# Embedding look-up and MLP on one core: eight fields instead of six looked up by one-hot matmuls, gathers ordered by field, turns on VectorE

**Profiler page.** How to read it: one execution, slowest core, us unless ns; L and a number is a source line. 1 busy time by engine, 2 the same in 40 slices (tenths; PEclk the granted TensorE clock), 3 DMA queues, 4 the chain that set the end, 5 groups by cost and what they waited for, 6 DMA issues and landing times.

```text
span 414.6 us, 5558 instructions
## 1 busy us (share of the span) xinstructions
PE 370.2 (89%) x2120; PEld 306.5 (74%) x2120; DVE 247.9 (60%) x251; ACT 110.2 (27%) x269; POOL 307.0 (74%) x330
## 2 busy tenths in 40 slices
PE   2894899999999999999999999999999999982662
PEld 1313788888788887888878988789888888862652
DVE  4003656577566787588857888667887678704000
ACT  0632123223132332233322333222333223301011
POOL 6777777777777777777777777777777777777771
PEclk9999999999599998899978999779999799985555
DMA  6039953329633368523696235872433323233231
GB/s 150 7 77 342 372 181 28 28 26 286 211 45 30 24 145 267 130 27 28 125 254 162 28 27 126 237 181 25 28 29 25 27 27 27 28 25 27 26 26 12
DMA packets 35004, 40.16 MB, mean 97 GB/s; under 512 B 10067, under 2 KB 29073, under 8 KB 34211
## 3 DMA queue, kind: packets, MB, share of 16 engines
q0 software_dynamic: 10240, 10.51, 25.8%
q1 hardware_dynamic: 20323, 29.04, 20.6%
q10 hardware_dynamic: 4416, 0.27, 0.6%
HBM read 39.71 MB, written 0.08 MB: 96 GB/s over the span
## 4 chain that ended last, share of the span: by engine, by line
PE 73%; DMA 9%; POOL 8%; issue 4%; ACTq 3%; DVE 1%; ACT 1%; POOLq 0%; DVEq 0%
PE looked_ps L592 36%; PE shared_ps L576 15%; PE tableT_ps L562 8%; POOL emb L288 8%; PE hidden_ps L629 6%; PE shared_ps L621 5%; DMA emb<-in_L_rec_tables,row_index 4%; DMA digits_dram<-digit_rows 3%; DMA digit_bc<-digits_dram 2%; ACTq L308 1%; PE hidden_ps L548 1%; DVE onehot L439 1%; DVE key L426 1%; ACT digit_rows L318 0%; PE tableT_ps L675 0%
## 5 line engine op out<-in xcount | busy, mean ns | idle before, releaser
L288 POOL DMA_INDIRECT emb<-in_L_rec_tables,row_index x320 | 305.3, 954 | 99.0 <-issue 91.7
L592 PE MATMUL looked_ps<-onehot,parts 128*128 128x512 f32 (+1 forms) x624 | 194.0, 437 | 0.0
L439 DVE TENSOR_TENSOR onehot<-key,group_id_ps 128x2048 fp32r<-128x2048 bf16 x78 | 178.1, 2283 | 16.6 <-PE looked_ps L592 16.1
L592 PEld LDWEIGHTS looked_ps<-onehot,parts 128*128 128x128 f32 (+1 forms) x624 | 114.4, 203 | 17.9 <-issue 0.9
L576 PEld LDWEIGHTS shared_ps<-tw_pair,tableT 128*128 128x128 f32 x600 | 81.7, 202 | 23.0 <-issue 14.5
L576 PE MATMUL shared_ps<-tw_pair,tableT 128*128 128x32 f32 x600 | 79.8, 278 | 10.6 <-DVE parts L446 7.3
L339 ACT ACTIVATE tableT<-tableT_ps 128x512 f32<-128x512 f32 x78 | 46.6, 597 | 107.2 <-PE tableT_ps L562 107.2
L446 DVE TENSOR_TENSOR parts<-shared_ps,parts 128x128 fp32r<-128x128 f32 x78 | 22.7, 291 | 68.5 <-ACT parts L347 68.5
L347 ACT ACTIVATE parts<-shared_ps 128x128 fp32r<-128x128 f32 x78 | 21.6, 277 | 114.4 <-PE shared_ps L576 114.4
L562 PEld LDWEIGHTS tableT_ps<-identity,table 128*128 128x128 f32 x300 | 39.9, 152 | 15.9 <-issue 7.2
L562 PE MATMUL tableT_ps<-identity,table 128*128 128x128 f32 x300 | 49.7, 290 | 0.0
(11 more groups left out here) (68 smaller groups left out, 104.0 us busy)
## 6 DMA issues: line engine op xcount, KB each, us to landing
table<-in_L_rec_tables SPq DMA_DIRECT2D x5, 3072.0 KB
digit_bc<-digits_dram SPq DMA_DIRECT2D x6, 1536.0 KB
emb<-in_L_rec_tables,row_index POOLq DMA_INDIRECT x320, 3.4
table<-in_L_rec_tables SPq DMA_DIRECT2D x1, 2048.0 KB
table<-in_L_rec_tables SPq DMA_DIRECT2D x1, 1024.0 KB, 6.1
table<-in_L_rec_tables SPq DMA_DIRECT2D x6, 53.0 KB
sparse_sb<-in_r_sparse_x SPq DMA_DIRECT2D x1, 208.0 KB, 2.6
tw_all<-in_L_rec_tw ACTq DMA_DIRECT2D x1, 128.0 KB, 22.4
```

Of the source, the lines that this page charges most:

```text
L288: pool.indirect_dma_start(out=emb[:, n % RING, e * D:(e + 1) * D], out_offset=None, in_=rows_v, in_offset=bass.IndirectOffsetOnAxis(ap=row ...
L439: dve.tensor_tensor(onehot[:, j % SLOTS, :], key[:, s % 2, :], group_id_ps[:, g:g + 1].to_broadcast([P, B]), ALU.is_equal)\
L592: last = pe.matmul(looked_ps[q][:, :], parts[0:rows, j % SLOTS, part, :], onehot[0:rows, j % SLOTS, q * BANK:(q + 1) * BANK], start=g == 0 ...
```

**Starting point.**

| | before |
|---|---|
| time, median of 3 runs | 415.67 us (415.21 to 416.88) |
| span of the profiled execution | 414.6 us |
| PE busy | 370.2 us (89%), 2120 matmuls |
| GpSimd busy | 307.0 us (74%) |
| VectorE busy | 247.9 us (60%) |
| ScalarE busy | 110.2 us (27%) |
| DMA moved | 40.16 MB, 97 GB/s mean |
| granted PE clock, 60 to 360 us | 0.92 to 0.95 of full |
| granted PE clock, 395 to 414 us | 0.50 of full |

**Reference program.**

```python
# B = 2048, F = 26 fields, CARD = 12500 rows per table, D = 64, DENSE = 13, H_BOT = 8, H_TOP = 16
dense_out = jnp.maximum(dense_x @ w1 + b1, 0.0) @ w2 + b2
emb = jax.vmap(lambda t, idx: t[idx], in_axes=(0, 1), out_axes=1)(tables, sparse_x)
interaction = jnp.concatenate([emb.reshape(emb.shape[0], -1), dense_out], axis=1)
logits = jnp.maximum(interaction @ tw1 + tb1, 0.0) @ tw2 + tb2
return jax.nn.sigmoid(logits)
```

**Modification.**

`LOOKED_UP` goes from 6 to 8, so 18 fields are gathered (288 indirect DMAs) and there are 104 steps. The gathers run field by field, 16 for each, into a ring of four fields. VectorE turns both the gathered rows and the table groups in blocks of 32x32 from SBUF to SBUF, in place of PE's transpositions and ScalarE's copies; the weights stand block-diagonal in `w_bd` to fit that layout, and the projection writes 64 columns per matmul. ScalarE makes the onehots, now step columns (1 where the key's group number is above the group's), by a steep sigmoid; the parts are differences between a group's projection and that of the group before. The digits that make the keys are turned on VectorE and are float16. The dense part is folded: `w2` and `tw1` are multiplied first. The projections have two banks of their own. Cut to its core:

```diff
-    LOOKED_UP = 6
+    LOOKED_UP = 8
     GATHERED = F - LOOKED_UP
-    RING = 2 * CHUNKS
+    RING = 4
+    TURNED = 2
...
+    FIRST_STEP, STEP, ADD, ISSUED, FIELD, LANDS = 15.0, 2.75, 1.8, 4.3, 20.0, 6.0
+    field_of_step, taken = [], 0
     for j in range(STEPS):
+        here = taken < LAST_FIELD and FIRST_STEP + STEP * j + ADD * taken >= ISSUED + FIELD * (taken + 1) + LANDS
+        field_of_step.append(taken if here else None)
+        taken += here
...
         def _(pool):
-            for n in range(ALL_CHUNKS):
...
+            for k in range(GATHERED):
+                if k >= RING:
+                    pool.wait_ge(embT_ready, k - RING + 1)
+                for slot in range(TILES):
+                    tg, t4 = divmod(slot, T4)
+                    at = (t4 * TGS + tg) * F + k
+                    if k == 0 and slot < 2:
+                        pool.wait_ge(index_ready, slot + 1)
+                    landed = last_gathered[tg] if k == LAST_FIELD else gathered[k % RING]
+                    pool.indirect_dma_start(
+                        out=emb[:, k % RING, slot * D:(slot + 1) * D], out_offset=None, in_=rows_v,
+                        in_offset=bass.IndirectOffsetOnAxis(ap=row_index[:, at:at + 1].bitcast(u32), axis=0),
+                    ).then_inc(landed, DMA)
...
         def _(act):
+            def make_onehot(j):
...
+                if j >= SLOTS:
+                    act.wait_ge(bank_done, (j - SLOTS + 1) * BANKS)
+                act.activation(onehot[:, j % SLOTS, :], key[:, s % 2, :], ACT.Sigmoid, bias=bias[:, g:g + 1],
+                               scale=STEEP).then_inc(onehot_ready, 1)
             def high(j):
+                act.wait_ge(diff_ready, j + 1)
...
+                act.activation(parts[:, j % SLOTS, 0, 0:cols], diff[:, j % 2, 0:cols], ACT.Copy)\
+                   .then_inc(high_ready, 1)
...
         def _(dve):
+            def turn_table(j):
...
+                if j >= 2:
+                    dve.wait_ge(projected, j - 1)
+                first = g * GROUP_BLOCKS
+                dve.transpose(tableT[:, j % 2, 0:cols].rearrange("p (d k i) -> p d k i", d=DBLKS, i=SUB),
+                              table[:, s % 2, first:first + blocks_of(g), :]
+                              .rearrange("p q (r d i) -> p d (q r) i", r=RUN, d=DBLKS)).then_inc(tableT_ready, 1)
+            def take(j):
+                dve.wait_ge(projected, j + 1)
...
+                dve.tensor_copy(own[:, j % 2, 0:cols], projected_ps[j % 2][:, 0:cols]).then_inc(taken_out, 1)
+            def difference(j):
...
+                    dve.tensor_tensor(diff[:, j % 2, 0:cols], own[:, j % 2, 0:cols], own[:, (j - 1) % 2, 0:cols],
+                                      ALU.subtract).then_inc(diff_ready, 1)
             def low(j):
+                dve.wait_ge(high_ready, j + 1)
+                dve.tensor_tensor(parts[:, j % SLOTS, 1, 0:cols], diff[:, j % 2, 0:cols],
+                                  parts[:, j % SLOTS, 0, 0:cols], ALU.subtract).then_inc(parts_ready, 1)
+            def turn_field(k):
+                dve.wait_ge(gathered[k % RING], fill(TILES * (k // RING + 1)))
+                if k >= TURNED:
+                    dve.wait_ge(field_added, k - TURNED + 1)
+                dve.transpose(embT[:, k % TURNED, :, :].rearrange("p d (s i) -> p d s i", i=SUB),
+                              emb[:, k % RING, :].rearrange("p (s d i) -> p d s i", d=DBLKS, i=SUB))\
+                   .then_inc(embT_ready, 1)
...
         def _(pe):
             def project(j):
+                pe.wait_ge(tableT_ready, j + 1)
+                if j >= 2:
+                    pe.wait_ge(taken_out, j - 1)
...
+                for b in range(blocks):
+                    for d in range(DBLKS):
+                        last = pe.matmul(projected_ps[j % 2][:, b * UNITS:(b + 1) * UNITS], turned[:, d, b, :],
+                                         w_bd[:, (GATHERED + s) * DBLKS + d, :], start=d == 0, stop=d == DBLKS - 1)
+                last.then_inc(projected, 1)
...
             for j in range(STEPS):
                 if j + LEAD < STEPS:
+                    project(j + LEAD)
+                look_up(j)
...
+                if waiting is not None:
+                    add_field(waiting)
+                waiting = field_of_step[j]
+            if waiting is not None:
+                add_field(waiting)
+            add_picked()
+            for k in late_fields:
+                add_field(k)
+            for tg in range(TGS):
+                pe.wait_ge(embT_ready, LAST_FIELD + tg + 1)
+                last = add_turned(LAST_FIELD, tg)
```

More of the change, by code:

```diff
@@ L185, in embedding_mlp_kernel @@
         index_ready = sem("index_ready")
-        digits_ready = sem("digits_ready")
-        digits_in_psum = sem("digits_in_psum")
-        digit_rows_ready = sem("digit_rows_ready")
+        bias_ready = sem("bias_ready")
+        digits_turned = sem("digits_turned")
         digits_stored = sem("digits_stored")
-        digits_loaded = [sem(f"digits_loaded{k}") for k in range(2)]
+        rows_loaded = [sem(f"rows_loaded{k}") for k in range(2)]
+        h_loaded = [sem(f"h_loaded{k}") for k in range(2)]
+        key_ready = sem("key_ready")
+        early_loaded = sem("early_loaded")
         table_loaded = [sem(f"table_loaded{k}") for k in range(2)]
-        early_loaded = sem("early_loaded")
+        gathered = [sem(f"gathered{r}") for r in range(RING)]
+        last_gathered = [sem(f"last_gathered{k}") for k in range(TGS)]
+        embT_ready = sem("embT_ready")
+        field_added = sem("field_added")
+        tableT_ready = sem("tableT_ready")
+        projected = sem("projected")
+        taken_out = sem("taken_out")
+        diff_ready = sem("diff_ready")
+        high_ready = sem("high_ready")
+        parts_ready = sem("parts_ready")
+        onehot_ready = sem("onehot_ready")
+        bank_done = sem("bank_done")
+        picked_ready = sem("picked_ready")
+        picked_summed = sem("picked_summed")
+        dense_turned = sem("dense_turned")
+        dense_w_in_psum = sem("dense_w_in_psum")
+        dense_w_ready = sem("dense_w_ready")
         bottom_in_psum = sem("bottom_in_psum")
         bottom_ready = sem("bottom_ready")
[L195 to L207, removed]
+        add_h_ready = sem("add_h_ready")
         others_ready = sem("others_ready")
@@ new lines, in _ @@
+            sp.dma_start(dense_sb[:, :, 0:DENSE], dense_v).then_inc(dense_loaded, DMA)
+            for q in range(QS):
+                sp.dma_start(w1_bd[q * SUB:q * SUB + DENSE, q * H_BOT:(q + 1) * H_BOT], w1)\
+                  .then_inc(dense_weights, DMA)
+                sp.dma_start(b1_sb[q * H_BOT:(q + 1) * H_BOT, :], b1.rearrange("(h o) -> h o", o=1))\
+                  .then_inc(dense_weights, DMA)
+            sp.dma_start(w2T[:, :], w2.rearrange("h d -> d h"), allow_slow_non_contiguous=True).then_inc(dense_weights, DMA)
@@ new lines, in _ @@
+            sp.dma_start(b2_sb[:, :], b2.rearrange("(h o) -> h o", o=1)).then_inc(dense_weights, DMA)
+            sp.dma_start(tw1_dense[:, :], tw1[F * D:F * D + D, :]).then_inc(dense_weights, DMA)
+            sp.dma_start(tb1_row[:, :], tb1.rearrange("(o h) -> o h", o=1)).then_inc(dense_weights, DMA)
+            sp.wait_ge(w_gathered_zeroed, 1)
+            for q in range(QS):
+                sp.dma_start(w_bd[q * SUB:(q + 1) * SUB, 0:GATHERED * DBLKS, q * H_TOP:(q + 1) * H_TOP],
+                             tw1_v[:, 0:GATHERED * DBLKS, :]).then_inc(weights_gathered, DMA)
@@ L261, in _ @@
                 load_table(s)
+                sp.wait_ge(key_ready, (s - 1) * BANKS)
+                load_rows(s)
                 sp.wait_ge(picked_ready, (s - 1) * BANKS)
-                load_digits(s)
+                load_h(s)
             sp.wait_ge(result_ready, 1)
-            sp.dma_start(out_v, result[:, :]).then_inc(stored, DMA)
-            sp.wait_ge(stored, DMA)
+            for k in range(0, T4, 2):
+                sp.dma_start(out_v[k], result[k * SUB:(k + 1) * SUB, :].rearrange("p (q t) -> p q t", q=QS))\
+                  .then_inc(stored, DMA)
@@ L279, in _ @@
             pool.iota(unit[:, :], [[1, H_TOP]], base=0, channel_multiplier=0,
                       allow_small_or_imprecise_dtypes=True).then_inc(constants, 1)
-            for n in range(ALL_CHUNKS):
-                tile, c = divmod(n, CHUNKS)
-                if n < 2 * CHUNKS and c == 0:
-                    pool.wait_ge(index_ready, tile + 1)
-                if n >= RING:
-                    pool.wait_ge(emb_transposed, n - RING + 1)
-                for e, f in enumerate(range(c * PER_CHUNK, (c + 1) * PER_CHUNK)):
+            pool.iota(quarter[:, :, :], [[1, QS], [0, H_TOP]], base=0, channel_multiplier=0,
+                      allow_small_or_imprecise_dtypes=True).then_inc(constants, 1)
@@ L348, in high @@
                    .then_inc(high_ready, 1)
[L350 to L355 removed]
             for j in range(LEAD):
[L359 removed]
```

(167 more changed lines are left out.)

528 lines of the change are left out of this document (235 added, 293 removed).

**Outcome.** New time over old: 1.079, so slower.

The changed kernel takes 449.04 us (median of four runs) against 415.52 us: a ratio of 1.079 (95% interval 1.075 to 1.082). One of the four, 456.32 us, fell in a slower state of the chip, in which the granted clock is lower, and is left out of the ratio. The profiled execution took 449.76 us, its span is 447.9 us.

The account below looks back on a forecast made before the run. GpSimd's gather issue was taken as the bound: last gather begun near 364.5 us, plus a 9.2 us tail and 1.1 us between span and measured time, gives 375 us, range 370 to 384.

Parts of the forecast that it names:

- the sum itself: GpSimd's gathers: 287 intervals of 1.25 to 1.26 us, 359 to 361.5 us, put the last start near 364.5 us.
- its condition: Look-up loop: the 104 steps end before the gathers, near 320 us from a first look-up near 20 us.
- The tail: After the last gather begins: landing, a VectorE turn, the head and a store in smaller pieces, 9.2 us.
- The step's length: Look-up loop: at most 3.2 us a step on PE by busy sums that count overlap, estimated at 2.8 us.
- the 3.3 us that hide behind the gathers: Look-up loop: a step of up to 3.3 us stays hidden behind GpSimd's gathers.
- One term of PE: PE, per look-up step: four projections of about 0.14 us instead of eight plus four transpositions.
- the eight look-up matmuls: PE, per look-up step: eight 512-column matmuls are kept, at most 0.31 us each.
- step columns on ScalarE: ScalarE, per look-up step: about 1.9 us at 0.83 ns a column, plus 0.28 us for the high part.
- The rival: In-order waits between VectorE, ScalarE and PE, or slow turns, stretch steps to 3.8 us: about 418 us; chance of slower 0.04.
- The granted clock: Look-up loop: dips of the granted clock are absorbed by the slack behind the gathers; no size given.

**Why the prediction was wrong.**

The prediction was 375 us, range 370 to 384; 449.0 us came out, on the other side of 415.5.

**The step that failed** is the sum itself: 32 gathers fewer at GpSimd's old pace, one every 1.25 to 1.26 us, so that the last begins near 364.5 us; and its condition, that the 104 look-up steps end earlier, near 320 us. Both took the gathers for a cost of GpSimd alone, so the new order, field by field instead of tile by tile, had no price, and the DMA engines were in no term of the sum. About 87% of the rows of most fields are one and the same table row (the clipped index). In the new order up to sixteen gathers in succession fetch that row, and the DMA engines are 0.90 busy while they move 27 GB/s, where 0.34 had been enough. Key rows and tables then land late, VectorE waits 77.8 us for key rows in its in-order queue, and PE and GpSimd stop behind it.

The main cause is this repetition in direct succession: with the gathered rows spread and nothing else changed the same kernel took 382.4 us; with the true rows but two fields taken in turn, 387.8 us. That is 61 to 67 us of the 74 us between forecast and outcome. And the kernel before, with all its gathers sent to one table so that neighbours share the repeated row, took 480.6 us instead of 415.8. The delay shows in two places. The last gather began at 412.5 us, 48 us later than forecast, 47.3 us of it GpSimd's wait for buffers that VectorE had not turned. And the look-ups ended at 423.9 us and not near 320, so that PE's work, and no longer the landing of the last gather, set the end: 35.4 us followed the start of the last gather, where 9.2 had been forecast.

Could it have been read beforehand? The index ranges stand in the inputs, and the clip in the kernel; that a repeated row slows the DMA can't be read from the profile of before alone, but its DMA share of 0.34 for 27 GB/s was there to be asked about. With spread rows the kernel before has 0.14 in the same stretch.

**Landing time and load.** The DMA engines were nine tenths busy where they moved only 27 GB/s. The Trainium skill, page "DMA: Bandwidth & Descriptors", section "Latency and other measured facts", gives the access latency of HBM as 0.2 us on average and 2 us at high load. The time from issue to landing holds more than one access, so it does not measure that figure, but it does not follow the bytes moved either: where gathers ran alone, the median was 3.3 us in the kernel before (27 GB/s, 116 to 145 us), 7.2 us in the changed kernel (21 GB/s, 400 to 414 us) and 2.6 us in the changed kernel with its rows spread (24 GB/s, 120 to 140 us).

**What was right.** GpSimd's issue does bound the kernel once the DMA is quick: with rows spread the chain that ended last is gathers and their issue for 96% of the span, and 382.4 us lies in the range. The terms were slightly off. In that run the last gather began at 372.5 us, not 364.5: 44 intervals were longer than 1.3 us and cost 9.2 us over 1.25 us each, against 13 and 3.3 us in the kernel before. The tail from there was 7.8 us, forecast 9.2 us.

**The step's length** was estimated at 2.8 us and measured, with rows spread, at 324.6 us / 104 = 3.1 us (look-ups from 21.2 to 345.8 us). This was still under the 3.3 us that hide behind the gathers. One term of PE was read wrongly: four projections of 0.14 us, 0.56 us a step, instead of eight. But each projection stands in the trace as two records. The kernel before has four a step too (x600 records for its 300), and the changed kernel's cost 105.5 us / 104 = 1.0 us a step:

```profile
L596 PE MATMUL projected_ps<-w_bd,tableT 128*128 128x64 f32 x800 | 105.5, 277 | 9.9 <-DVE tableT L443 9.9
```

That 2.8 us still fits a plain step, without a gathered field (2.74 us, from 85.42 to 88.16 us), is in part luck: the eight look-up matmuls took 2.15 us a step where at most 2.48 had been put. The mean is above it mainly because 15 gathered fields are multiplied between the steps, one of them in 1.7 us (92.83 to 94.56 us). The other parts: step columns on ScalarE 2.01 us, forecast 1.9; the table turn on VectorE 0.70 us. In the changed kernel as measured a step took 403 us / 104 = 3.9 us on average.

**The rival** put the opposite outcome at 3.8 us a step and 418 us, by slow turns or by waits between VectorE, ScalarE and PE. The average step came out near that, and the in-order waits did pass the delay on, but neither was its source: with rows spread, the turns and the order of the waits were all in place and the step took 3.1 us. **The granted clock** fell to 0.50 to 0.63 of full (148 to 160 us) once PE had stood still from 145 to 152 us; the prediction held such dips for absorbed. They went with PE's holes here: with rows spread it was 1.00 over the whole of 60 to 340 us. What they added to the 449.0 us was not measured apart.

**Where the queue order comes in.** Moving the key rows ahead of the table gave 421.4 us, 28 us less. So the order made the clogged DMA dearer; with a quick one, in the run with rows spread, VectorE waited only 1.4 us for key rows. What the table loads and the remaining waits cost one by one in that run was not taken apart.

**What to carry to other kernels.**

When gathers are reordered, ask which addresses follow each other in the queue, not only how many gathers there are: look at how the indices are distributed after clipping, and keep gathers of different tables in turn, two are already enough for most of it. Read the DMA busy share beside the GB/s; a high share at a low rate is time in which every other load is late, even if the engine that issues the gathers keeps its pace. A wait for such a load in an in-order engine stops everything behind it, so loads with a deadline should have slack that is counted at the slowed rate.

**What the runs showed of the hardware.**

- A gather packet of 1 KB held a DMA engine 0.07 us with spread rows and 0.38 to 0.50 us where neighbouring gathers fetched mostly one row: more than five times as long for the same bytes. Where about 87% of a gather's rows were one row, but 20 fields or two fields took turns, it was 0.17 and 0.19 us. It is the row and not the table: sixteen gathers in a row of one table with spread rows cost 0.07 us a packet. Whether the memory or the path to it holds such packets back was not tested.
- GpSimd's own time for a gather did not change with it: a median of 944 or 945 ns in all of these runs.
- 32x32 turns on VectorE took 701 ns for 512 columns and 1237 ns for 1024 of 32-bit data; a sigmoid of 2048 columns on ScalarE took 2005 ns.
- Some gathers took GpSimd 1.0 to 1.46 us rather than 0.94: 13 of 320 in the kernel before, 23 of 288 in the changed one, 43 of 288 in that with rows spread. Why was not tested.
